# Deformable convolutions on one core: which sampled columns are multiplied, and whether the images are a loop

## The edit

**Ten rows.** A position differs from its tap's centre by less than 2.999 rows, so source block t can only be read by target rows 4t - 3 - d to 4t + 6 - d, where d = -1, 0, 1 is the tap's row (rows_of). These are ten rows of the twelve in three target blocks.

**Stage 4.** pieces gets the tap and yields only the reached rows: 280 columns for an interior unit instead of 336, and 168 to 224 for the first and last unit instead of 224. Units t = 3 and t = 4 cross from one bank to the other, as before.

**Stage 2.** G's columns are put into another order: target row first, then tap, then column of the picture. For that the positions are stored row by row in the block (runs of 28 numbers, 112 bytes), and a load is read in four runs for each partition (2016 and 1008 bytes); ACT's and DVE's column operations read `cm` in four runs of 252. A half h is then two target rows with all taps. A pair with t = r keeps its 12 matmuls of 504 columns. A pair with t = r - 1 keeps the first half, and in the second half 168 and 84 columns are left, as two separate products; with t = r + 1 it is the first half that shrinks. Such a pair has 18 matmuls: 6 of 504, 6 of 168 and 6 of 84 columns. G itself is built in full, as before. In the weight products of stage 2 the right operand of a tap is now eight runs of 28 numbers (four in the last step) instead of two runs of 112.

**No loop.** In the NEAR band the images of stages 2 and 4 are written out on every engine (over_images); the ANY band keeps its loops.

```diff
+def rows_of(t, tap):
+    d = tap // 3 - 1
+    return max(0, RB * t - d - 3), min(S, RB * (t + 1) - d + 3)
...
-def store_positions_sp(sp, b, to, pos, msk, k):
+def store_positions_sp(sp, b, to, pos, msk, k, by_row=False):
...
+    if by_row:
+        to = to.rearrange("r (i k j) -> k (r i) j", i=RB, j=S)
+        view = lambda t: t[:].rearrange("k h q -> k (h q)").rearrange("k (h i j) -> k (h i) j", j=S)
...
         src = pos_d[b, p.loads[n]]
+        if self.by_row:
+            each = src.rearrange("(i x) -> i x", i=RB)
+            sp.dma_start(self.cm[:, n % 2].rearrange("p k j -> p (k j)").rearrange("p (i x) -> p i x", i=RB),
+                         each[:, JW // RB:].partition_broadcast(BP)).then_inc(self.s_cmin[n % 2], 16)
+            sp.dma_start(self.row[:, slot, :].rearrange("p (i x) -> p i x", i=RB),
+                         each[:, 0:JW // RB].partition_broadcast(BP)).then_inc(self.s_rowin[slot], 16)
+            return
...
+    def column_or_mask(self, slot, i):
+        if not self.by_row:
+            return self.cm[:, slot, i, :]
+        both = self.cm[:, slot].rearrange("p k j -> p (k j)")
+        return both.rearrange("p (i c x) -> p i c x", i=RB, c=2)[:, :, i, :]
+    def as_loaded(self, t):
+        return t.rearrange("p (i x) -> p i x", i=RB) if self.by_row else t
...
-                act.activation(self.dcol[:], self.cm[:, m % 2, 0, :], ACT.Abs,
+                act.activation(self.as_loaded(self.dcol[:]), self.column_or_mask(m % 2, 0), ACT.Abs,
...
+def over_images(eng, band, a, z, image):
+    if band == NEAR:
+        for b in range(a, z):
+            image(b)
+    else:
+        with eng.Fori(a, z) as b:
+            image(b)
...
+        ROW = TAPS * S
+        def reached(t, r, h):
+            if smp.plan is plans[ANY]:
+                return [(0, 2 * ROW)]
+            spans = []
+            for i in range(2):
+                taps = [n for n in range(TAPS)
+                        if rows_of(t, n)[0] <= RB * r + 2 * h + i < rows_of(t, n)[1]]
+                if taps:
+                    spans.append((i * ROW + taps[0] * S, i * ROW + (taps[-1] + 1) * S))
+            if len(spans) == 2 and spans[0][1] == spans[1][0]:
+                spans = [(spans[0][0], spans[1][1])]
+            return spans
...
-                            mm = three_passes(pe, ps_x[:, q, 0:JW // 2],
-                                              lambda a: xt[:, t, a, ct * 128:(ct + 1) * 128],
-                                              lambda a: g[:, n % GS, a, half(h)],
-                                              n == pairs[0], n == pairs[-1])
+                            for i, (lo, hi) in enumerate(reached(t, r, h)):
+                                at = h * 2 * ROW
+                                mm = three_passes(pe, ps_x[:, q, lo:hi],
+                                                  lambda a: xt[:, t, a, ct * 128:(ct + 1) * 128],
+                                                  lambda a: g[:, n % GS, a, at + lo:at + hi],
+                                                  n == pairs[0] and not i, n == pairs[-1])
...
-                                    lambda a: xo[:, ct, a, at:at + w, tap * BP:(tap + 1) * BP],
+                                    lambda a: xo[:, ct, a, at:at + w, :].rearrange(
+                                        "p r (i k j) -> p (r i) k j", k=TAPS, j=S)[:, :, tap, :],
...
-                with pe.Fori(0, B - 1) as b:
-                    image(b, False)
+                over_images(pe, band, 0, B - 1, lambda b: image(b, False))
...
-        def pieces(u):
-            rs = now["units"][u][1]
+        def pieces(u, tap):
+            t, rs = now["units"][u]
+            reach = rows_of(t, tap) if smp.plan is plans[NEAR] else (0, S)
             for i, grp in enumerate(GROUPS):
-                both = [r for r in rs if r in grp]
-                if both:
-                    a, w = (both[0] - rs[0]) * BP, len(both) * BP
-                    at = (both[0] - grp[0]) * BP
+                lo = max(reach[0], RB * max(rs[0], grp[0]))
+                hi = min(reach[1], RB * (min(rs[-1], grp[-1]) + 1))
+                if lo < hi:
+                    a, at, w = (lo - RB * rs[0]) * S, (lo - RB * grp[0]) * S, (hi - lo) * S
                     yield i, slice(a, a + w), slice(at, at + w)
```

More of the change, by code:

```diff
@@ L609, with __init__ @@
 class Sampler:
-    def __init__(self, nc, c, stage, kept, plan, pos_slots, g_at, g_free):
+    def __init__(self, nc, c, stage, kept, plan, pos_slots, g_at, g_free, by_row=False):
         def sb(name, shape, dt=F32):
             return c.enter_context(nc.sbuf_tensor(f"{stage}_{name}", shape, dt))
-        self.kept, self.plan, self.slots = kept, plan, pos_slots
+        self.kept, self.plan, self.slots, self.by_row = kept, plan, pos_slots, by_row
         self.row = sb("row", [BP, pos_slots, JW])
@@ L694, in dve @@
                 dve.wait_ge(k.s_hcol, since(L * b + m + 1))
-                dve.tensor_tensor(self.col[:, m % self.slots, :], self.dcol[:],
-                                  self.cm[:, m % 2, 1, :], ALU.mult).then_inc(k.s_col, 1)
+                dve.tensor_tensor(self.as_loaded(self.col[:, m % self.slots, :]),
+                                  self.as_loaded(self.dcol[:]), self.column_or_mask(m % 2, 1), ALU.mult
+                                  ).then_inc(k.s_col, 1)
             dve.wait_ge(k.s_drow, since(P * b + n + 1))
@@ L774, in g_free @@
             was = before_in_slot(n)
-            if was >= 0 or not isinstance(b, int):
+            if was >= 0 or not (isinstance(b, int) and b == 0):
                 act.wait_ge(k.s_pair, since(len(smp.plan.pairs) * b + was + 1))
@@ L864, in emit @@
                 done = image(0, begun, True, False)
-                with sp.Fori(1, B - 1) as b:
-                    done = image(b, begun, False, False)
+                over_images(sp, band, 1, B - 1, lambda b: image(b, begun, False, False))
                 image(B - 1, begun, False, True)
@@ L920, in emit @@
                     sampled(0, [n], False)
-                with act.Fori(0, B - 1) as b:
-                    image(b, False)
+                over_images(act, band, 0, B - 1, lambda b: image(b, False))
                 image(B - 1, True)
@@ L969, in emit @@
                     sampled(0, [n], False)
-                with dve.Fori(0, B - 1) as b:
-                    image(b, False)
+                over_images(dve, band, 0, B - 1, lambda b: image(b, False))
                 image(B - 1, True)
@@ L1288, in emit @@
                 image(0, True)
-                with sp.Fori(1, B) as b:
-                    image(b, False)
+                over_images(sp, band, 1, B, lambda b: image(b, False))
                 store(B - 1)
@@ L1319, in split, with image @@
                                    ACT.Copy, scale=kept.inv_of("h")).then_inc(k.s_hhhi, 1)
-                with act.Fori(0, B) as b:
+                def image(b):
                     split(b, 0)
@@ L1336, in emit @@
                     smp.acts = 0
+                over_images(act, band, 0, B, image)
             both_bands(act, kept, 1, emit)
@@ L1394, in emit @@
                 image(0, True, False)
-                with dve.Fori(1, B - 1) as b:
-                    image(b, False, False)
+                over_images(dve, band, 1, B - 1, lambda b: image(b, False, False))
                 image(B - 1, False, True)
@@ L1434, in sample @@
                         for mt in range(CT):
-                            for i, cols, at in pieces(u):
+                            for i, cols, at in pieces(u, n0 + d):
                                 first = (mt, i) not in begun
@@ L1443, in sample, with image @@
                     mm.then_inc(k.s_unit if j == NY - 1 else k.s_out, 1)
-                with pe.Fori(0, B) as b:
+                def image(b):
                     begun = set()
@@ L1452, in emit @@
                         sample(b, u, j, begun)
+                over_images(pe, band, 0, B, image)
             both_bands(pe, kept, 1, emit)
```

10 lines of the change are left out of this document (6 added, 4 removed).

## The computation

```python
offset = conv2d(x, w_p, b_p); m = sigmoid(conv2d(x, w_m, b_m))
p = p0 + pn + offset                                # 9 taps per pixel, a row and a column each
x_off = g_lt*gather(lt) + g_rb*gather(rb) + g_lb*gather(lb) + g_rt*gather(rt)   # bilinear
return einsum('bchwn,ocn->bohw', x_off * m, w_c)
```

## Baseline

| | |
|---|---|
| median of 3 runs | 5185.75 us |
| the profiled execution | 5187.09 us, span 5185.2 us |
| stages 1 to 5, from first to last | 0 to 207, to 1820, to 2122, to 3868, to 5185 us |
| PE busy | 4669.4 us (90%) |
| DVE, ACT, POOL busy | 2645.9, 2264.0, 642.5 us |
| granted TensorE clock, mean | 0.947 of full speed |
| DMA moved | 393.76 MB, mean 76 GB/s |

### Profiler output for the unedited kernel

How to read it: one execution, slowest core, us unless ns; L and a number is a source line. 1 busy time by engine, 2 the same in 40 slices (tenths; PEclk the granted TensorE clock), 3 DMA queues, 4 the chain that set the end, 5 groups by cost and what they waited for, 6 DMA issues and landing times. The chain is left out here.

```text
span 5185.2 us, 107964 instructions
## 1 busy us (share of the span) xinstructions
PE 4669.4 (90%) x42040; PEld 3429.0 (66%) x42040; DVE 2645.9 (51%) x4107; ACT 2264.0 (44%) x4153; POOL 642.5 (12%) x756
## 2 busy tenths in 40 slices
PE   4499999999999947799999999999987988898887
PEld 2287888888888924566666666766655655565554
DVE  5634344444444156534444343443437777776774
ACT  4634333333334246423333333333326666666664
POOL 0000000000000000000000000000003454454453
PEclk9799999999999978899999999999998989998898
DMA  4212222212212053312113121131203333323331
GB/s 167 84 53 72 78 63 72 64 61 71 81 54 78 33 177 115 92 43 83 60 52 94 46 83 60 53 94 46 82 26 85 89 83 94 85 62 85 84 88 47
DMA packets 124144, 393.76 MB, mean 76 GB/s; under 512 B 34798, under 2 KB 53726, under 8 KB 119444
## 3 DMA queue, kind: packets, MB, share of 16 engines
q1 hardware_dynamic: 123636, 386.44, 24.7%
HBM read 300.32 MB, written 66.18 MB: 71 GB/s over the span
## 5 line engine op out<-in xcount | busy, mean ns | idle before, releaser
L140 PE MATMUL m_ps_y<-weights,m_hh 128*112 128x512 f16 (+1 forms) x6720 | 1366.5, 360 | 37.0 <-issue 23.0
L140 PEld LDWEIGHTS l_ps_h<-l_xo,weights 128*128 128x128 f16 x13824 | 1169.7, 98 | 47.5 <-issue 13.8
L140 PE MATMUL l_ps_h<-l_xo,weights 128*128 128x224 f16 (+1 forms) x13824 | 1192.0, 248 | 9.8 <-issue 9.1
L140 PEld LDWEIGHTS m_ps_y<-weights,m_hh 128*112 128x112 f16 x6720 | 846.0, 131 | 480.5 <-issue 54.1
L1854 DVE SCALAR_TENSOR_TENSOR a_sm<-a_ring,a_sm 112x392 f16<-112x392 f32 (+9 forms) x1408 | 626.8, 492 | 252.3 <-ACT a_sm L1998 249.7
L1998 ACT ACTIVATE a_sm<-a_ring 112x392 f16<-112x392 f32 (+9 forms) x1408 | 558.3, 451 | 322.7 <-PE a_ring L2114 212.0
L1741 POOL TENSOR_TENSOR a_sm<-a_sm,a_mask 112x392 f16<-112x392 f16 (+4 forms) x640 | 524.3, 831 | 633.0 <-DVE a_sm L1854 574.5
L1374 DVE TENSOR_TENSOR m_y<-m_ps_y,m_y 112x512 f16<-112x512 f32 x280 | 178.3, 637 | 798.8 <-ACT m_y L1330 798.6
L2135 PE MATMUL a_acc<-a_sm,a_v 112*64 112x392 f16 (+7 forms) x6720 | 540.6, 293 | 34.6 <-ACT a_raw L1981 23.5
L1330 ACT ACTIVATE m_y<-m_ps_y 112x512 f16<-112x512 f32 x280 | 154.4, 552 | 912.0 <-PE m_ps_y L140 912.0
L2102 PE MATMUL a_ring<-a_stacks 128*112 128x336 f16 (+11 forms) x1984 | 429.7, 303 | 79.4 <-DVE a_sm L1854 51.7
(11 more groups left out here) (177 smaller groups left out, 4046.3 us busy)
## 6 DMA issues: line engine op xcount, KB each, us to landing
l_cm<-pos_d SPq DMA_DIRECT2D x56, 882.0 KB, 5.9
m_cm<-pos_d SPq DMA_DIRECT2D x56, 882.0 KB, 6.5
a_stacks<-q_d SPq DMA_DIRECT2D x288, 98.0 KB, 2.3
h_d<-l_h SPq DMA_DIRECT2D x56, 448.0 KB, 3.2
o_h<-h_d SPq DMA_DIRECT2D x56, 448.0 KB, 3.8
m_h<-h_d SPq DMA_DIRECT2D x56, 448.0 KB, 3.4
l_row<-pos_d SPq DMA_DIRECT2D x56, 441.0 KB, 7.0
m_row<-pos_d SPq DMA_DIRECT2D x56, 441.0 KB, 7.1
```

Of the source, the lines that this page charges most:

```text
L140: mm = pe.matmul(out, lhs(a), rhs(b), start=start and i == 0, stop=stop and i == 2, skip_group_check=True)
```

## Forecast, written ahead of the run

The prediction took PE's stream of matmuls to bound stages 2 and 4. Savings of 56 + 56 + 41 + 18 = 171 us off 5187.1 us gave 5016, predicted as 5015 us at the median, range 4996 to 5076.

## On the chip

Change in run time: -3.4%.

The changed kernel takes 5008.09 us (median of four runs, 5004.61 to 5012.68); the kernel before, run beside it, 5184.69 us. The ratio is 0.9658, with a 95% interval of 0.9647 to 0.9670. The profiled execution, the longest of the four, took 5012.68 us, with a span of 5010.9 us: 174.3 us less than before, where the prediction's sum was 171.

What follows compares the result with a forecast made beforehand.

Steps and rivals of the forecast that it cites:

- Term 1: Stage 2 sampling: pairs with t not r shrink from 2550 to 1950 ns, saving 56 us (51 to 59).
- Term 2: Stage 4 sampling: 18,144 fewer columns, less the cost of short pieces, save 56 us (50 to 60.5).
- Term 3: Stage 2 loop edges: without the jump each of six edges saves 6.80 us, 41 us in all.
- The second window: Stage 2, image 6 into image 7: 18.34 us without jump or gap, taken as the model for every written-out boundary.
- Term 4: Stage 4 loop edges: a chain through DVE remains, so seven edges save 2.5 us each, 18 us (15 to 21).
- (a): Stage 2 weight products reading eight runs of 28 instead of two of 112: cost taken as nothing, at most 30 us.
- 54 weight products still in 5.17 us: Sign in PE's stage 2 timeline that shorter operand runs cost nothing; a longer weight product would be wrong.
- (b): Loads in four runs: some 10% longer, 7.0 us to 7.7; only stage 2's first is on the path, about 0.5 us.
- the jumps were not the cause: Rival, stages 2 and 4: straight code stalls for instructions at each image like the loop; 5074 us, chance 0.06.
- A short matmul costs its weight load: Rival, sampling in stages 2 and 4: each new short matmul costs 98 ns; 5096 us, chance 0.05.
- Runs of 28 break the stream: Rival, stage 2 weight products: each run costs 2.5 ns, adding 242 us; 5257 us, chance 0.05.
- No effect: Rival: the far band is taken or full spans are given, so only loads and stores worsen; 5187 us, chance 0.04.

Runs made afterwards that it cites:

- stage 2 whole: Changed kernel with full spans (504 columns, 12 matmuls a pair) in stage 2, stage 4 keeping its ten rows: 5068.46 us, ratio 0.9774.
- runs of 112: Changed kernel whose stage 2 weight products read two runs of 112 numbers, of the wrong pixels: 4997.48 us (one run).
- runs of 4: Changed kernel whose stage 2 weight products read runs of 4 numbers, of the wrong pixels: 5098.08 us (one run).
- the moved loop of stage 3: Changed kernel with 64 short products (128 PE instructions) added once ahead of stage 3's loop: 5013.86 us (one run).
- whole pieces: Changed kernel with all pixels of the unit's target blocks multiplied in stage 4, stage 2 keeping its ten rows: 5068.94 us, ratio 0.9780.
- images written out: Kernel before with only the images of stages 2 and 4 written out, full spans kept: 5120.14 us, ratio 0.9874.
- second and third experiment: Second: kernel before with only its images written out, 5120.14 us; third: changed kernel with only PE's images written out, other engines looping, 5009.57 us.
- the loops of the change: Changed kernel with its images put back into hardware loops on all engines, ten rows kept: 5117.58 us, ratio 0.9871.
- the kernel before, 36 further: Kernel before with 36 more PE instructions (18 short products, run once) ahead of stage 2's loop: 5223.66 us, ratio 1.0073.
- the moved loops: Changed kernel with images back in loops and 36 more PE instructions, run once, ahead of stage 2's loop: 5079.39 us, ratio 0.9800.

## Review

### Why the prediction was right, and where it was not

The time and its main cause were right: PE's stream set the end, and columns and jumps left it. That the sum came within 4 us was in part luck, as the sizes below show. The terms, each as a run showed it alone:

- **Term 1**, 56 us predicted: 57.6 us (stage 2 whole). The mechanism held; the 84-column matmul was mis-sized. The pair takes 1.94 us, so 6 x 37.5 ns as the line of the earlier trace rows says, not the 40 of attention's row. This row starts a run of mixed sizes and was a poorer neighbour than the line.
- **Term 2**, 56 us: 56.1 us between the two profiled executions, but that is luck. The pieces of 56 columns cost no more than the line either: 24 matmuls of 56 and 224 columns take 1.46 us, and 12 x (25.8 + 95.8) ns are 1.46. An image saves 7.47 us (214.80 to 207.33), and eight of them 59.8. The profiled execution of the changed kernel shows less because its first image started slowly: 16.27 us from the first product to the first sampling, with 3.83 us of waiting for DVE's y, and then 24 products in 6.87 us that take 5.18 elsewhere (granted clock 0.89 from 2044 to 2060 us). Four experiments with the same stage 4 (stage 2 whole, runs of 112, runs of 4, and the moved loop of stage 3) have starts of 13.00 to 14.79 us and stages of 1659.0 to 1660.8, which is 59 to 61 us less than with whole pieces (1720.0, start 14.35). So the reached rows are worth about 60 us, the term's upper end; what sets the length of the start stays open.
- **Term 3**, 41 us: 42.6 us (images written out). The second window of the earlier trace rows was the right model of a written-out edge.
- **Term 4**, 18 us (15 to 21): 23.3 us, outside its own range. Of these, 1.9 us are in the stage's start (16.09 us before, 14.22 written out), which differs as much between kernels with the same stage 4. The seven edges save 21.4, 3.06 each, where 2.5 were taken: the prediction let the 48 products keep their 12.09 us, but without the jump's gap the clock didn't fall (1.00 for 0.86) and they take 10.57. From an image's last matmul to the next sampling it is 12.41 us, not 13.1.
- **(a)**, taken as nothing with an upper end of 30 us: 8.7 us. Here the step failed. The trace had a row for it, with 0.31 ns a run as one of two readings; the runs show 0.12 ns. The upper end counts all 96,768 runs, but 24,192 were there before; the 72,576 that are new give 22.5 us at 0.31 ns, and 8.6 at 0.12. "54 weight products still in 5.17 us" is 5.22.
- **(b)** 7.0 to 7.7 us predicted for a row load: 8.2, and `cm` 5.9 to 6.5, with 166,275 packets for 124,144. Over the ten kernels with loads in four runs a row load takes 7.7 to 8.4 us and `cm` 6.2 to 6.5, over the three with one run 7.0 to 7.2 and 5.9 to 6.1. The direction held and the size was somewhat low, although the prediction's 7 ns a packet are 5.5 by its own two rows; the cover of 18 us held, as no wait for l_gh or a DMA stands inside an image of stage 2.
- **Left out**: stage 3's 4.5 us. The prediction took a stage that the diff does not touch as unchanged. It also counted six "issue" waits in stage 2; there were six more, of 9.1 us, behind them. The windows of term 3 hold both, so the sum didn't suffer, but the second stall is what made the price depend on the place.

Stage 2 adds up: 42.6 + 57.6 - 8.7 = 91.5, its difference in the table, and the 8.7 stand there twice: between runs of 28 and 112 in the changed kernel, and between stage 2 whole and the kernel before written out (1577.4 - 1568.7). Stage 4 is 23.3 + 56.1 = 79.4, as both of its intermediate kernels take 1720.0. With stage 3's 4.5 that is 175.4 us; 1.1 were lost between and around them, and 174.3 remain. The forecast's 171 came so near because (a), 9 us too favourable, was made up for, by luck, by terms 1, 3 and 4 and stage 3, 13 us too small.

The rivals: *the jumps were not the cause* fell with the second and third experiment. *A short matmul costs its weight load* fell with the pair's 1.94 us: with 98 ns for each of its 12 short matmuls it would take 2.45. The line gives 37.5 ns at 84 columns and 25.8 at 56, with a weight load each, and the trace after bears that out (1.94 us for the pair, 1.46 for the chunk). The Trainium skill's 81 ns ("TensorE: Matmul & The Clock Gate", "Back-to-back issue gap") is for 128 columns; the trace disagrees, as its matmuls of 112 columns take 49.3 ns. *Runs of 28 break the stream* was the right place with a price 20 times too high: 0.12 ns a run, where 1.8 would have decided (2.4, if only the new runs are counted). *No effect* fell with the pairs and chunks.

One thing stood in none of the prediction's rows. The 41 us of term 3 were the price of jumps at one place in the code. With the ten rows alone, in loops, the kernel takes 5118 us, and rows and jumps look like 67 and 109 us; with the jumps taken out first they look like 112 and 65.

### What to carry to other kernels

Where one engine's stream sets the end and its matmuls lie on a line, price a change from that line, short matmuls included, and count runs of the operand as a small cost paid many times. A window across a loop's edge beside one without a jump gives the edge's price, but only for the place where the loop's code now lies; compare loop and straight code by a version of each with its code moved a little, before an edit to the body is judged by its time. A stage that the diff doesn't touch can still change, if its code moved.

### What the runs showed of the hardware

- A taken jump of PE in stage 2 cost 6.5 us (24.28 - 17.80) where no second stall followed, 6.8 (25.14 - 18.34) with 17 matmuls ahead of the second stall, and with two ahead of it 13.0 (30.79 - 17.80) in the loops of the change and 11.0 (29.35 - 18.34) in the kernel before, 36 further. The first stall is 2.8 to 3.8 us, and the second ends 6.4 to 6.65 us after PE starts again. Most of the rest is clock. The granted clock is 0.69 in the 10.19 us behind the only stall of the moved loops, so partly the lower level of 1.2 GHz; the same work, a pair and 54 products, takes 7.15 us in the changed kernel. After a stall of 3.29 us the lower clock thus costs 3.0 us, nearly as much as the stall. The window (columns as in the earlier trace rows):

```profile
427.95:438.14 10.19, 10.19 (x72) 8.07 (x73) 2.11 (x2) 1.04 (x1) 0.00 (x0) 0.69 0.45 135
```

- Stage 3's loop, some 1,760 instructions of PE, ran its four passes with 6 packets of instructions in that stretch at one place and 34 at another, 128 instructions further.
- At full clock, a matmul of 56, 84, 168, 224, 280 or 504 columns with a weight load of its own costs its columns at 2.4 GHz and 2.5 ns (56 and 84 are read from sums with larger ones: 1.46 us for the chunk, 1.94 for the pair). In stage 2's products of 224 columns each further run of the moving operand comes on top, at 0.12 to 0.16 ns.
